# Projection with K first, x in four pieces, four split buffers, score tiles beside jobs only, ScalarE's attention unrolled

### Which function is being tuned?

```python
q = hidden_state @ Wq + bq          # x: (2, 1024, 512), 32 heads of 16
k = hidden_state @ Wk + bk          # 8 groups, each shared by 4 heads
v = hidden_state @ Wv + bv
scores = einsum('bhqd,bhkd->bhqk', q, k) / sqrt(16)
x = layernorm(x + softmax(scores) @ v ... @ Wo + bo)
x = layernorm(x + moe(x))           # 32 experts, top 6, and a shared expert
```

### What was edited?

The order of the jobs in a block becomes K, Q0, Q1, Q2, Q3. Block 0 of x is loaded in four pieces of 128 rows, each with a semaphore, and each is transposed as it lands; Wk is loaded ahead of Wq, and Wv and the bias of V behind block 1 of x. The three-part buffers become four instead of two. Unit 0 is loaded after the second job of block 1 instead of after the whole block. The 24 early score tiles run from the last job of block 1 on: two beside every job of blocks 2 and 3 and two beside the V of block 2, none beside the V of block 3. The transposes of gate_w move from the start of attention into block 3. ScalarE's attention program is written out for all 16 units instead of a loop over 12 of them.

```diff
-        SKIPPED = (NBLK - EARLY) * (2 * JOBS + BT) - EARLY_TILES
 
         def early_tile(blk, j, a):
 
-            i = (blk - EARLY) * (2 * JOBS + BT) + 2 * j + a - SKIPPED
-            return i if i >= 0 else None
+            if blk == EARLY - 1:
+                return a if j == JOBS - 1 else None
+            if blk < EARLY or j == JOBS and (blk > EARLY or a > 1):
+                return None
+            return 2 + (blk - EARLY) * (2 * JOBS + 2) + 2 * j + a
...
         def project_sync(sp):
-            sp.dma_start(x_in[0][:], xf[0:BLK, :].rearrange("(t p) h -> p t h", p=P)).then_inc(x_loaded[0], 16)
+            for t in range(BT):
+                sp.dma_start(x_in[0][:, t, :], xf[t * P:(t + 1) * P, :]).then_inc(x_first[t], 16)
+            sp.dma_start(Wk_sb[:], Wk.rearrange("(c p) n -> p c n", p=P)).then_inc(wk_loaded, 16)
             sp.dma_start(Wq_sb[:], Wq.rearrange("(c p) n -> p c n", p=P)).then_inc(wq_loaded, 16)
-            for dst, src in ((Wk_sb, Wk), (Wv_sb, Wv)):
-                sp.dma_start(dst[:], src.rearrange("(c p) n -> p c n", p=P)).then_inc(w_loaded, 16)
...
-                if blk == EARLY:
-                    for k in range(2):
-
-                        sp.wait_ge(parts_stored[k], 3 * 16 * (JOBS + 1))
-                    load_unit(sp, 0, 0)
                 for j in range(JOBS):
...
+                    if blk == EARLY - 1 and j == 1:
+                        for k in range(QB):
+
+                            sp.wait_ge(parts_stored[k], 3 * 16 * ((m + QB - k) // QB + 1))
+                        load_unit(sp, 0, 0)
...
         def project_tensor(pe):
-            pe.wait_ge(consts_made, 5)
+            pe.wait_ge(consts_made, 1)
+
+            def turn_first(t):
+                pe.wait_ge(x_first[t], 16)
+                for c in range(HC):
+                    last = nc.tensor.transpose(bank(t)[:, c * P:(c + 1) * P], x_in[0][:, t, c * P:(c + 1) * P], ident[:])
+                last.then_inc(x_turned, 1)
...
-                    w = Wq_sb[:, :, j * P:(j + 1) * P] if j < HC else Wk_sb[:]
+                    w = Wk_sb[:] if j == 0 else Wq_sb[:, :, (j - 1) * P:j * P]
...
+                    if j == 0 and blk == NBLK - 1:
+                        pe.wait_ge(gw_loaded, 16)
+                        for c in range(HC):
+                            last = nc.tensor.transpose(bank(0)[:, c * E:(c + 1) * E], gw_rows[:, c * P:(c + 1) * P],
+                                                       ident[0:E, 0:E])
+                        last.then_inc(gw_turned, 1)
...
         def attend_sync(sp):
-            for k in range(2):
+            for k in range(QB):
 
-                sp.wait_ge(parts_stored[k], 3 * 16 * (JOBS * NB + 1))
+                sp.wait_ge(parts_stored[k], 3 * 16 * (JOBS * NBLK // QB + 1))
...
         def attend_scalar(act):
...
-            by_units(act, emit)
+            for u in range(UNITS):
+                emit(u, u % 3, u // 3)
```

More of the change, by code:

```diff
@@ L64 @@
 GR = 4
+QB = 4
 def build(nc, x, Wq, bq, Wk, bk, Wv, bv, Wo, bo, gate_w, w_gate_up, w_down, ws_gate_up, ws_down, out):
@@ L135, in build @@
         qk_rest = [sb(f"qk_rest{k}", [P, BLK], F32, st1) for k in range(2)]
-        qk_split = [sb(f"qk_split{k}", [P, 3, BLK], BF16, st1) for k in range(2)]
+        qk_split = [sb(f"qk_split{k}", [P, 3, BLK], BF16, st1) for k in range(QB)]
         st1.close()
@@ L216, in build @@
         st2.close()
+        wk_loaded = sem("wk_loaded")
+        bias_loaded = sem("bias_loaded")
         wq_loaded = sem("wq_loaded")
-        w_loaded = sem("w_loaded")
+        wv_loaded = sem("wv_loaded")
         w2_loaded = sem("w2_loaded")
@@ L225, in build @@
         bias_ready = sem("bias_ready")
+        x_first = [sem(f"x_first{t}") for t in range(BT)]
         x_loaded = [sem(f"x_loaded{k}") for k in range(2)]
@@ L238, in build @@
         part3 = sem("part3")
-        parts_stored = [sem(f"parts_stored{k}") for k in range(2)]
+        parts_stored = [sem(f"parts_stored{k}") for k in range(QB)]
         gw_loaded = sem("gw_loaded")
@@ L361, in project_sync @@
         def project_sync(sp):
-            sp.dma_start(x_in[0][:], xf[0:BLK, :].rearrange("(t p) h -> p t h", p=P)).then_inc(x_loaded[0], 16)
+            for t in range(BT):
+                sp.dma_start(x_in[0][:, t, :], xf[t * P:(t + 1) * P, :]).then_inc(x_first[t], 16)
+            sp.dma_start(Wk_sb[:], Wk.rearrange("(c p) n -> p c n", p=P)).then_inc(wk_loaded, 16)
             sp.dma_start(Wq_sb[:], Wq.rearrange("(c p) n -> p c n", p=P)).then_inc(wq_loaded, 16)
-            for dst, src in ((Wk_sb, Wk), (Wv_sb, Wv)):
-                sp.dma_start(dst[:], src.rearrange("(c p) n -> p c n", p=P)).then_inc(w_loaded, 16)
             with nc.allow_non_contiguous_dma(reason="biases as columns"):
-                sp.dma_start(bias_in[:, 0:HC], bq.rearrange("(c p) -> p c", p=P)).then_inc(w_loaded, 16)
-                sp.dma_start(bias_in[:, HC:HC + 1], bk.rearrange("(c p) -> p c", p=P)).then_inc(w_loaded, 16)
-            sp.dma_start(bv_bc[:], bv.rearrange("(a n) -> a n", a=1).broadcast_to([P, KV])).then_inc(w_loaded, 16)
+                sp.dma_start(bias_in[:, 0:HC], bq.rearrange("(c p) -> p c", p=P)).then_inc(bias_loaded, 16)
+                sp.dma_start(bias_in[:, HC:HC + 1], bk.rearrange("(c p) -> p c", p=P)).then_inc(bias_loaded, 16)
             sp.dma_start(x_in[1][:], xf[BLK:2 * BLK, :].rearrange("(t p) h -> p t h", p=P)).then_inc(x_loaded[1], 16)
+            sp.dma_start(Wv_sb[:], Wv.rearrange("(c p) n -> p c n", p=P)).then_inc(wv_loaded, 16)
+            sp.dma_start(bv_bc[:], bv.rearrange("(a n) -> a n", a=1).broadcast_to([P, KV])).then_inc(wv_loaded, 16)
             sp.dma_start(gw_rows[:], gate_w).then_inc(gw_loaded, 16)
@@ L386, in project_sync @@
                     for s in range(3):
-                        dst = q_parts[j * P // HD:(j + 1) * P // HD, s, :, tok] if j < HC else k_parts[s, :, tok]
-                        sp.dma_start(dst, qk_split[m % 2][:, s, :]).then_inc(parts_stored[m % 2], 16)
+                        dst = k_parts[s, :, tok] if j == 0 else q_parts[(j - 1) * P // HD:j * P // HD, s, :, tok]
+                        sp.dma_start(dst, qk_split[m % QB][:, s, :]).then_inc(parts_stored[m % QB], 16)
+                    if blk == EARLY - 1 and j == 1:
+                        for k in range(QB):
+                            sp.wait_ge(parts_stored[k], 3 * 16 * ((m + QB - k) // QB + 1))
+                        load_unit(sp, 0, 0)
                 if blk == EARLY:
@@ L404, in project_pool @@
                 pool.wait_ge(consts_made, 3 + k)
[L405 to L410, removed]
-        def project_tensor(pe):
-            pe.wait_ge(consts_made, 5)
+            for m in range(NBLK * JOBS):
+                pool.wait_ge(rest_ready, m + 3)
+                settle(pool)
+                nc.gpsimd.tensor_copy(qk_split[m % QB][:, 1, :], qk_rest[m % 2][:]).then_inc(part2, 1)
+        def project_tensor(pe):
+            pe.wait_ge(consts_made, 1)
[4 more added lines that the diff above has]
+                last.then_inc(x_turned, 1)
             def turn(blk, c):
@@ L417, in turn @@
                 if c == 0:
-                    pe.wait_ge(x_loaded[k], 16 * (blk // 2) + 16)
+                    pe.wait_ge(x_loaded[k], 16 * (blk // 2 + k))
                 pe.wait_ge(xT_act if c % 2 == 0 else xT_dve, 2 * blk + c // 2 + 1)
@@ L431, in early @@
                     pe.wait_ge(qk_loaded[0], LOADS)
+                    pe.wait_ge(full_ready, JOBS * EARLY + 2)
                 pe.wait_ge(s_reduced, i + 2)
@@ L441, in early @@
                 last.then_inc(s_ready, 1)
-            for c in range(HC):
-                turn(0, c)
-            pe.wait_ge(wq_loaded, 16)
+            for t in range(BT):
+                turn_first(t)
+            pe.wait_ge(wk_loaded, 16)
             for blk in range(NBLK):
@@ L453, in project_tensor @@
                     pe.wait_ge(full_ready, JOBS * blk + j + (1 if blk < EARLY else JOBS - 2))
-                    if j == HC:
-                        pe.wait_ge(w_loaded, 80)
-                    w = Wq_sb[:, :, j * P:(j + 1) * P] if j < HC else Wk_sb[:]
+                    if j == 1 and blk == 0:
+                        pe.wait_ge(wq_loaded, 16)
+                    w = Wk_sb[:] if j == 0 else Wq_sb[:, :, (j - 1) * P:j * P]
                     for c in range(HC):
@@ L464, in project_tensor @@
                         turn(blk + 1, j)
+                    if j == 0 and blk == NBLK - 1:
[4 more added lines that the diff above has]
+                        last.then_inc(gw_turned, 1)
+                pe.wait_ge(wv_loaded, 32)
                 pe.wait_ge(v_kept, blk + 1)
@@ L482, in keep @@
                 nc.scalar.activation(xT[blk % 2][:, c, :], bank(0), ACT.Copy).then_inc(xT_act, 1)
-            for c in (0, 2):
-                keep(0, c)
+            for t in (0, 2):
+                act.wait_ge(x_turned, t + 1)
```

(27 more changed lines are left out.)

### What did one profiled run look like?

How to read it: one execution, slowest core, us unless ns; L and a number is a source line. 1 busy time by engine, 2 the same in 40 slices (tenths; PEclk the granted TensorE clock), 3 DMA queues, 4 the chain that set the end, 5 groups by cost and what they waited for, 6 DMA issues and landing times.

```text
span 1485.0 us, 33739 instructions
## 1 busy us (share of the span) xinstructions
PE 1389.4 (94%) x13433; PEld 686.3 (46%) x13433; DVE 852.6 (57%) x985; ACT 658.1 (44%) x1293; POOL 212.8 (14%) x381
## 2 busy tenths in 40 slices
PE   7898999999999999999999979899999999999990
PEld 4444444434434443444443334334444378877870
DVE  3377888878888888888886236725242111111114
ACT  2224777767777777777777522101000011011112
POOL 1102400000000000000003241000000113333320
PEclk9999999999999999999999998999999999999995
DMA  5436201111101111101132275302101079999957
GB/s 183 120 91 209 50 22 33 43 39 41 43 12 42 43 44 37 43 25 28 47 100 69 66 264 192 129 2 84 67 18 57 22 274 344 337 330 336 324 143 234
DMA packets 92022, 170.28 MB, mean 115 GB/s; under 512 B 10464, under 2 KB 32096, under 8 KB 90864
## 3 DMA queue, kind: packets, MB, share of 16 engines
q1 hardware_dynamic: 79216, 138.84, 29.5%
q0 software_dynamic: 5696, 12.78, 3.9%
q10 hardware_dynamic: 6976, 16.78, 2.9%
HBM read 128.19 MB, written 39.78 MB: 113 GB/s over the span
## 4 chain that ended last, share of the span: by engine, by line
PE 81%; issue 6%; DVE 4%; ACT 3%; DMA 3%; POOL 1%; SPq 1%; ACTq 0%; POOLq 0%; DVEq 0%
PE pair L761 14%; PE pair L778 13%; PE pair L714 13%; PE pair L1499 11%; PE pair L1239 10%; PE pair L1259 6%; PE pair L1509 5%; PE pair L458 4%; ACT probs L860 2%; PE pair L939 2%; PE pair L439 1%; DVE rowmax L836 1%; DMA f_in<-total 1%; ACT o_sb L850 1%; PE pair L1488 1%
## 5 line engine op out<-in xcount | busy, mean ns | idle before, releaser
L836 DVE TENSOR_REDUCE rowmax<-pair 128x1 f32<-128x1024 f32 x512 | 603.4, 1218 | 92.4 <-PE pair L714 76.1
L860 ACT ACTIVATE probs<-pair 128x512 f32<-128x512 f32 x1024 | 536.1, 602 | 171.9 <-PE pair L778 167.5
L778 PE MATMUL pair<-Qa,Ka 99*32 99x512 bf16 x4096 | 408.4, 382 | 10.6 <-ACT probs L860 8.6
L714 PE MATMUL pair<-Ka,Qa 96*32 96x512 bf16 x3904 | 393.4, 382 | 0.0
L761 PE MATMUL pair<-probs,V_unit 128*32 128x512 f32 x2048 | 267.9, 597 | 6.0 <-ACT probs L860 2.4
L778 PEld LDWEIGHTS pair<-Qa,Ka 99*32 99x32 bf16 x4096 | 116.6, 97 | 173.8 <-ACT probs L860 90.8
L714 PEld LDWEIGHTS pair<-Ka,Qa 96*32 96x32 bf16 x3904 | 111.0, 97 | 176.5 <-DVE rowmax L836 81.8
L1239 PE MATMUL pair<-sx,wsgu 128*128 128x512 f32 (+1 forms) x384 | 175.2, 612 | 4.3 <-DVE s_hid L1331 4.1
L1499 PEld LDWEIGHTS pair<-xgT,wgu 128*128 128x128 f32 (+1 forms) x1536 | 162.7, 183 | 16.8 <-issue 15.3
L1499 PE MATMUL pair<-xgT,wgu 128*128 128x96 f32 (+1 forms) x1536 | 162.4, 265 | 1.2 <-ACT xgT L1533 1.2
L1239 PEld LDWEIGHTS pair<-sx,wsgu 128*128 128x128 f32 (+1 forms) x384 | 69.9, 186 | 100.1 <-issue 95.0
(11 more groups left out here) (151 smaller groups left out, 891.8 us busy)
## 6 DMA issues: line engine op xcount, KB each, us to landing
wgu<-in_L_ffn_w_gate_up SPq DMA_DIRECT2D x32, 1408.0 KB, 10.5
wd<-in_L_ffn_w_down SPq DMA_DIRECT2D x32, 512.0 KB, 5.2
o_raw<-o_sb SPq DMA_DIRECT2D x32, 256.0 KB, 2.1
q_parts<-qk_split SPq DMA_DIRECT2D x48, 128.0 KB
Qa<-q_parts SPq DMA_DIRECT2D x32, 192.0 KB
wd<-in_L_ffn_w_down SPq DMA_DIRECT2D x32, 192.0 KB, 7.3
x_in<-in_L_attn_hidden_state SPq DMA_DIRECT2D x4, 1024.0 KB, 6.9
Qa<-q_parts SPq DMA_DIRECT2D x32, 128.0 KB
```

Of the source, the lines that this page charges most:

```text
L714: mm = nc.tensor.matmul(pair[n % 2][c:c + 32, half * 512:(half + 1) * 512], Qa[buf][0:KR, qb, h, qt * P + c:qt * P + c + 32], Ka[buf][0:KR ...
L778: mm = nc.tensor.matmul(bank(4 + (buf + n) % 3)[c:c + 32, :], Ka[buf][0:KM, kt * P + c:kt * P + c + 32], Qa[buf][0:KM, qb, h, :], start=Tr ...
L836: nc.vector.tensor_reduce(rowmax[qb][:, n:n + 1], tile[:], AX.X, ALU.max).then_inc(s_reduced, 1)
L860: nc.scalar.activation(probs[s % 2][:, h, :], bank(4 + (buf + n) % 3), ACT.Exp).then_inc(exp_done, 1)
```

### How fast was the old version?

| what | value |
|---|---|
| time, median of 3 runs | 1490.91 us (1490.23 to 1491.71) |
| the profiled execution: its time, its span | 1486.81 us, 1485.0 us |
| TensorE busy with matmuls | 1389.4 us, 94% of the span |
| VectorE, ScalarE, GpSimd busy | 852.6, 658.1, 212.8 us |
| projection ends, attention's first matmul | 127.38 us |
| granted clock 70 to 80 us, 120 to 130, 130 to 140 | 0.66, 0.78, 0.88 (1.00 in the other stretches read to 240 us) |

### What did the forecast say?

TensorE, in order, was taken to bound the projection, with three waits in it. From 1490.9 us, plus 2 for attention's later start, minus 1 for ScalarE's loop, it forecast about 1492 us, 1487 to 1496 in 8 of 10 cases.

### Faster or slower?

The edit saved 0.62% of the run time.

The changed kernel took 1481.32 us (1480.58 to 1482.55, 4 runs) against 1490.57 us (1489.93 to 1491.71, 4 runs) for the kernel before: ratio 0.9938, 95% interval 0.9921 to 0.9955, so 6.7 to 11.8 us faster. The profiled executions differ by less: spans of 1485.0 and 1480.8 us, because the execution of before that was profiled took 1486.81 us, some 4 us less than the median of its timed runs.

What follows compares the result with a forecast made beforehand.

Steps and rivals of the forecast that it cites:

- a later start of attention: End of the projection on TensorE: attention starts near 129.4 us instead of 127.4, 2 us later.
- The loop: ScalarE's attention loop: at most 4.4 us of idle time is loop overhead, mostly hidden; 1 us given back.
- The front: Projection's start: block 1's first transpose still waits for a DMA, which lands about 1 us sooner.
- Unit 0's keys: Projection, block 1's last job: TensorE's wait grows from 4.8 to about 7.8 us; keys land near 58.7.
- The end: Projection's last job ends near 118.6 us instead of 115.9; the 11 us chain to attention's start stays.
- V of block 2: Projection: two score tiles fewer beside this stage return about 1.4 us.

### Why was the prediction wrong?

The time came out 9.3 us below before, where about 1 us more was forecast: 2 us for a later start of attention, less 1 us for the loop. One step failed, the one on ScalarE's loop, which runs 12 of attention's 16 units in four rounds of three. The others came out within a microsecond, but a cost behind the start of attention was not in the sum.

**The loop: the step that failed.** The prediction read that 167.5 of ScalarE's 171.9 us of idle time were ended by TensorE, left at most 4.4 us to the loop, called that mostly hidden and gave 1 us back. The main cause of the measured outcome is this loop. With ScalarE's attention written out, and nothing else changed, the kernel took 1475.96 us, 15.1 less than before (11.6 to 18.2); with the whole change and the loop kept it took 1493.82 us, slower than before. In the trace of before, ScalarE copies an output tile every 21.62 us, but where its loop goes round, the step is 24.9 us; three such breaks cost 12.4 us with the step behind each. Written out, no break is left there; a loop of two rounds in place of four kept one break of three and took 1480.89 us. Two readings were at fault:

- What ended an idle time is not all that filled it. When the loop went round, ScalarE stood still for 2.06 us, and the timeline put this down to TensorE. But the scores of the next exponential were made at 303.09 us, 2.72 us before it started, where within a unit that lag is some 0.44 us: they were ready before the idle time began. The chain of waits had the same gap as 2.40 us of "issue", time in which the engine waited for nothing that the profile shows, ahead of the loop's own instruction.
- The price had to be read on the engine that sets the end. The profile of before showed 8.6 us that TensorE waited for exponentials ahead of its score matmuls; the prediction had no term for them. They were eight waits of up to 1.6 us: six of them, 8.1 us, at the three places where the loop goes round. With the loop written out, 0.5 us was left, the two at the end of attention. At two of the three places the granted clock also fell behind the wait, to 0.74 and 0.83 in two windows of 4 us behind the first. The three steps with a turn are 9.9 us over the rhythm, and those behind them 2.5 more; that the clock made these is read from the windows, not tried.

**The front: right in size.** About 1 us was to come from loading block 1 of x sooner, and TensorE's first transpose of block 1 starts 1.4 us sooner (14.13 against 15.57 us). It was to wait for that load still. In the trace of the changed kernel the first job held it instead, which started at 8.93 us and took 5.20 us, where a later one takes 3.44. With the same projection and ScalarE's loop put back, the first job took 3.67 us, the load did hold the transpose, and it started at 13.67 us. What made the one first job longer, no run showed.

**Unit 0's keys: right.** TensorE's wait for the keys of attention's first unit was forecast to grow from 4.8 to 7.8 us and the keys to come at 58.7 us; the trace has 7.69 us and 58.08.

**The end: right.** The projection's last job was to end near 118.6 us and ended by 117.9. (V of block 2, with two score tiles fewer, was to give back 1.4 us on the way; it took 5.6 us instead of 7.7.) The chain behind it (its result is split and stored, and then the row maxima are sent) was to stay and to hold attention until 129.4 us, and TensorE waits 7.55 us for the DMA of the maxima and starts at 129.49. So by this trace, taking the score tiles out of the last V brought attention's start no nearer.

**Attention's first unit: a cost not seen.** From attention's first matmul to ScalarE's second copy of an output tile took 48.7 us before (127.38 to 176.04), and 50.8 us in the changed kernel (129.49 to 180.28): 2.1 us more. With the same projection and the loop put back the second copy came at 180.28 us as well. The granted clock falls once more in that unit, to 0.83 over 10 us in both traces of this projection, where it was 1.00. The wait for the second set of maxima is 1.96 us, where it was 1.32, but with the old projection and ScalarE's loop in two rounds it was 2.06, and the stretch took 48.7 us all the same. Windows of the kernel before (window, its length, TensorE's busy time; the two last ahead of GB/s are the granted clock and the DMA share):

```profile
127.00:137.00 10.00, 9.62 (x116) 4.12 (x120) 6.15 (x6) 6.29 (x12) 0.00 (x0) 0.73 0.97 344
...
147.00:157.00 10.00, 8.54 (x132) 3.60 (x128) 7.68 (x7) 6.92 (x14) 3.02 (x5) 1.00 0.28 74
```

The same stretches from attention's start in the changed kernel:

```profile
129.00:139.00 10.00, 9.51 (x112) 4.19 (x116) 5.98 (x5) 5.99 (x11) 0.00 (x0) 0.71 0.90 310
...
149.00:159.00 10.00, 8.04 (x104) 3.46 (x99) 5.63 (x5) 5.08 (x10) 2.88 (x5) 0.83 0.31 66
```

That the clock makes most of the 2.1 us is argued from these windows, not tried. Together with the later start of attention the projection's part costs 4.2 us in the traces, and 2.2 to 5.5 us in the timed runs that kept the loop.

**What stays open.** The parts do not add up to the last microseconds. Written out alone, the loop gives 15.1 us, and the new projection alone costs 2.8, which makes 12.3 us less; the two together measured 9.3 less. So the loop is worth 15.1 us beside the old projection and 12.5 beside the new one. The kernel before ranged over 6.4 us in the runs beside the experiments. What follows attention took 646.7 us in its trace, 650.7 in that of the changed kernel, and 647.6 to 648.6 in the other three; no run separated these 3 us.

### What carries over to other kernels?

An engine that is busy 44% of the span can still hold up the one that is busy 94%, in a few places that no average shows: look for breaks in the rhythm of a repeated instruction, and price them on the engine that sets the end. Before an idle time is booked to the engine that ended it, see in the chain whether the idle engine had issued its own wait by then, and whether what it needed was ready earlier. And a loop on an engine that feeds another within a few buffers can cost each time it goes round, as ScalarE's did here; then fewer and longer rounds already help.

### What did the runs show of the hardware?

One turn of ScalarE's loop lengthened the rhythm of attention by 3.0 to 5.9 us in seven turns, whether three or six units stood in the loop. ScalarE had two gaps in each, of 2.0 to 2.4 and of 1.4 to 1.7 us. The DMA queue q14, which the profile lists as one for instructions, moved 38 packets in the kernel before, 24 with ScalarE's attention written out alone, and 32 with two rounds; nothing but ScalarE's attention program differs between these kernels. Around each of the seven turns it moved three. At the first turn of the kernel before they start near 304.0, 306.4 and 308.6 us, the first two inside ScalarE's gaps (303.74 to 305.81 and 306.40 to 308.07). With ScalarE's attention written out alone it moved three in 140 us (300 to 440), some 65 us apart, without a break. That the gaps are the fetching of the loop's first instructions fits this, but no run showed which instructions a packet held.

The page "Runtime: NRT & Kernel Launch" of the Trainium skill, section "Instruction fetch mechanics", says that a taken branch to a target outside the part of the program that is held at that moment makes the engine wait until a DMA has fetched it; the three packets around each turn agree. The page "Advanced Engine Details and Errata" of the Trainium skill, "Control Flow Timing", gives about 108 ns for a compare-and-branch; by that figure three turns would cost 0.3 us, an estimate from that page, and the measured 12.4 us decide: what a turn costs here is not the branch alone.

Not every loop showed such a cost. VectorE's goes round once a unit in all these kernels, and the 21.62 us rhythm shows nothing of it; GpSimd and SyncE kept the same loop of four rounds when ScalarE's was written out, and no break was left.
